# The tanh gelu of layer 1 as one ScalarE function, and two-ahead banks in the gated layer

## The chip, the core and the metric

The kernel runs on one core of a Trainium2 chip. The metric is device microseconds (us) of one execution. TensorE (PE) multiplies matrices into PSUM, ScalarE (ACT) applies activation functions, VectorE (DVE) does elementwise and reduction work, GpSimd (POOL) and SyncE (SP, which issues the DMAs) do the rest. The engines run side by side and each one executes its own instructions strictly in the order written; they meet through semaphores.

## What is computed

Four layers over an input x of 4 lanes x 256 tokens x 128 channels. Each layer does `x = x + tanh(g_xattn[l]) * attention(layernorm(x), ctx)` with 16 heads of 8 channels, then `x = x + tanh(g_ffn[l]) * experts(layernorm(x))`. The experts differ by layer. In all of them a router picks one or two of 8 experts per token, but every expert is computed for every token and weighted by its gate:

```python
# layer 0: relu, top 2.   layer 3: relu with bias, top 1.
# layer 1: top 2, and
h = gelu_new(x @ w_fc[e] + b_fc[e])       # 0.5*v*(1 + tanh(0.79788*(v + 0.044715*v**3)))
y += gate[e] * (h @ w_proj[e] + b_proj[e])    # hidden width 512
# layer 2 (gated): 8 routed experts and a shared one, hidden width 128
y += gate[e] * ((silu(x @ w1[e]) * (x @ w3[e])) @ w2[e])
```

All of it is float32, and the inputs include masks, biases and a time decay in the attention of layers 0, 1 and 3; layer 2 attends within a window of 4 tokens.

## The kernel before

One layer of one lane is a phase; there are 16 phases (phase n is layer n // 4, lane n % 4). The program on each engine is a loop over 18 **slots**. In slot n the attention of phase n (called `a`), the expert part of phase n - 2 (`f`) and the tail of the attention of phase n - 1 (`prev`) run interleaved, while the projections of phase n + 1 (`nxt`) are made in the last steps. Each slot has 10 **steps** s. So the experts of layer 0 run in slots 2 to 5, those of layer 1 in slots 6 to 9 (beside attention of layer 1 in slots 6 and 7 and of layer 2 in slots 8 and 9), those of layer 2 in slots 10 to 13 and those of layer 3 in slots 14 to 17. The order of the work is written out by hand in the four per-engine loops; no planner moves anything.

What a step s holds on PE: `max_scores(a, s)` (four matmuls into smax, whose row maxima DVE takes in `reduce_max`, line 1078), `down(f, s-1)` (the second matrix of expert s - 1, into ybank), `up(f, s+1)` (the first matrix of the next expert, into hbank, one bank for each half u), `exp_scores(a, s-2)` (scores again with the maximum subtracted, into sexp), in odd steps `turn_max` (a transpose of the maxima, which DVE's `add_max` at line 1098 adds to the queries for the next steps), and at certain steps `times_v`, `turn_sums` (step 1 for prev, 7 for a), `turn_heads` (step 2, prev) and `out_project` (step 3, prev). `max_scores(a, s)` waits for the maxima of step s - 1, and in even steps also for `add_max`. `exp_scores` has one buffer, so it waits for the exponential of the step before. `up(f, s+1)` waits until the hidden values of the same bank have been taken out.

ACT in a step: `copy_sums`/`copy_heads` where due, the hidden units of expert s + 1, then `exponentials(a, s-2)` (line 877, or 875 beside layer 2's narrow window). `copy_heads(prev)` stands at step 2, ahead of both, and waits for PE's `turn_heads`.

Layer 1's gelu before: for each half u of an expert ACT makes `pre_act` = v (two Identity passes of 128x256, line 924) and `gelu_t` = v squared (two more, line 924); DVE makes (v^2 + 1/0.044715) * v (`gelu_inner`, line 1210); ACT takes its tanh (line 936); DVE makes (tanh + 1) * v (`gelu_out`, line 1219), and the factor 0.5 sits in the gate (line 1203). The layer-3 counterpart is two Relu passes with bias per half (line 914), and layer 0's is one pass of 128x512 (line 909).

Layer 2 (gated) before: `up` writes w1's product to hbank bank 0 and w3's to bank 1, for every expert; ACT takes the tanh of half the first (line 930) as soon as it is there; DVE multiplies (`glu_hidden`, lines 1227 and 1232). The next expert's `up` waits until both have been read. The routing is a chain of tiny DVE operations: `choose_experts` (lines 1170 to 1181) and `make_gates` (lines 1189 to 1203), which in a gated slot stand in step 0 behind `reduce_max(a, 0)`.

## Time and profile before

| | |
|---|---|
| median of 3 runs | 873.36 us (869.87 to 876.31) |
| the profiled execution's own time | 869.51 us |
| its span | 867.8 us, mean granted TensorE clock 0.952 |
| busy, share of the span | PE 761.7 us (88%), DVE 597.8 (69%), ACT 439.1 (51%), POOL 100.7 (12%) |
| the chain that ended last | PE 61%, DVE 16%, ACT 10%, issue 8% |

The busy time of PE is the union of overlapping, pipelined matmuls, so even a PE with 97% busy may be waited for by nobody else. The slots are found in the timeline: DVE's addition of the experts' sum to x (line 1262) ends the experts of a phase, and its 16 starts (145.58, 193.78, 241.97, 291.18, 349.50, 409.64, 464.99, 521.63, 564.90, 613.55, 660.01, 706.19, 756.63, 803.20, 836.02 and 864.96 us) cut the span into slots.

### The profile page before, as it was taken

What the parts mean: (1) busy time and instruction counts of PE and PEld (TensorE: products, weight loads), DVE (VectorE), ACT (ScalarE), POOL (GpSimd) and SP (SyncE); (2) the same over time, 40 slices, a digit from 0 to 9 for tenths busy, and PEclk for the clock granted to TensorE, in tenths of its full rate; (3) what the DMA queues carried; (4) which work ended last, traced back from release to release, by engine and by line L of the source; (5) the groups of instructions that cost most, each with busy time, mean ns of one, the idle gap of its engine ahead of it and who ended that gap; (6) DMA issues with size and microseconds to landing.
All of it is one profiled execution on the core that took longest, in us unless ns stands there. A gap on an engine that the chain in (4) does not pass through costs nothing.

```text
span 867.8 us, 18220 instructions
## 1 busy us (share of the span) xinstructions
PE 761.7 (88%) x6290; PEld 615.0 (71%) x6320; DVE 597.8 (69%) x2468; ACT 439.1 (51%) x898; POOL 100.7 (12%) x164
## 2 busy tenths in 40 slices
PE   3567999999999798898888988889797999999997
PEld 2343687878787676676777875667565678888987
DVE  4657566666567798895896978967787875665232
ACT  1252545344445697795886863423233354545443
POOL 4757111010000000000010000101010100000000
PEclk9976999999999999998999998967899999999999
DMA  6645001000001130000000000100000000000000
GB/s 164 194 129 147 26 2 37 14 2 2 1 2 49 49 99 2 0 2 2 2 1 2 1 2 26 50 1 2 1 1 1 2 1 2 7 3 2 7 8 7
DMA packets 22154, 22.74 MB, mean 26 GB/s; under 512 B 3104, under 2 KB 15920, under 8 KB 22064
## 3 DMA queue, kind: packets, MB, share of 16 engines
q1 hardware_dynamic: 22064, 21.57, 8.9%
q8 instruction: 53, 0.87, 0.4%
q14 instruction: 37, 0.30, 0.1%
HBM read 21.04 MB, written 0.52 MB: 25 GB/s over the span
## 4 chain that ended last, share of the span: by engine, by line
PE 61%; DVE 16%; ACT 10%; issue 8%; DMA 2%; SPq 2%; POOL 1%; ACTq 0%; DVEq 0%
PE ybank L534 18%; PE hbank L534 16%; PE smax L534 10%; PE sexp L534 9%; PE cbank L534 6%; DVE smax L1078 4%; ACT gelu_t L924 4%; ACT pre_act L924 3%; DVE hidden L1219 3%; DVE acc L1248 2%; PE cbank L662 1%; DMA up_in<-in_up_w 1%; DVE row_max L1078 1%; DVE qm_stack L1098 1%; ACT probs L877 1%
## 5 line engine op out<-in xcount | busy, mean ns | idle before, releaser
L877 ACT ACTIVATE probs<-sexp 128x1024 f32<-128x1024 f32 x96 | 99.0, 1031 | 101.1 <-PE sexp L534 98.7
L534 PE MATMUL ybank<-down_a,hidden 128*128 128x128 f32 x1024 | 129.4, 279 | 1.6 <-DVE acc L1248 1.6
L534 PEld LDWEIGHTS ybank<-down_a,hidden 128*128 128x128 f32 x1024 | 119.2, 192 | 8.2 <-issue 2.3
L534 PE MATMUL hbank<-normed_hi,up_hi 128*128 128x256 f32 x384 | 116.2, 303 | 4.8 <-ACT gelu_t L924 4.1
L1078 DVE CUSTOM_DVE_ANT_0 smax<-smax,mask 128x256 f32<-128x256 f32 x224 | 88.0, 454 | 38.5 <-PE smax L534 30.9
L534 PE MATMUL hbank<-normed_lo,up_hi 128*128 128x256 f32 x384 | 107.8, 281 | 0.0
L534 PE MATMUL hbank<-normed_hi,up_lo 128*128 128x256 f32 x384 | 107.7, 281 | 0.0
L1248 DVE SCALAR_TENSOR_TENSOR acc<-ybank,gate_use,acc 128x128 f32<-128x128 f32 x224 | 67.8, 344 | 43.8 <-PE ybank L534 43.4
L534 PEld LDWEIGHTS hbank<-normed_hi,up_hi 128*128 128x128 f32 x384 | 72.5, 189 | 12.1 <-issue 8.7
L534 PE MATMUL ybank<-down_b,hidden 128*128 128x128 f32 x512 | 66.4, 284 | 7.5 <-issue 7.1
L534 PEld LDWEIGHTS hbank<-normed_lo,up_hi 128*128 128x128 f32 x384 | 72.5, 189 | 0.0
L534 PEld LDWEIGHTS hbank<-normed_hi,up_lo 128*128 128x128 f32 x384 | 72.3, 188 | 0.0
L1078 DVE DVE_READ_ACCUMULATOR2_ANT row_max<- 128x1 f32 x512 | 71.4, 139 | 0.0
L534 PE MATMUL smax<-k_stack,q_stack 32*128 32x256 f32 x480 | 63.7, 342 | 8.5 <-DVE qm_stack L1098 3.7
L914 ACT ACTIVATE hidden<-hbank,hid_bias 128x256 f32<-128x256 f32 x128 | 50.1, 475 | 41.2 <-PE hbank L534 41.2
L534 PEld LDWEIGHTS ybank<-down_b,hidden 128*128 128x128 f32 x512 | 61.5, 197 | 12.0 <-issue 11.0
L534 PEld LDWEIGHTS sexp<-qm_stack,k_stack 32*128 32x128 f32 x512 | 40.7, 196 | 40.5 <-issue 33.1
L534 PE MATMUL sexp<-qm_stack,k_stack 32*128 32x256 f32 x512 | 68.2, 346 | 0.0
L534 PE MATMUL cbank<-probs,v_cols 128*32 128x256 f32 (+1 forms) x1024 | 67.4, 383 | 0.0
L924 ACT ACTIVATE pre_act<-hbank,hid_bias 128x256 f32<-128x256 f32 x128 | 54.2, 483 | 19.4 <-DVE hidden L1219 15.3
L1078 DVE CUSTOM_DVE_ANT_0 smax<-smax,decay 128x256 f32<-128x256 f32 x128 | 50.4, 454 | 19.1 <-PE smax L534 18.8
L413 POOL TENSOR_SCALAR attn_var_eps<-attn_mean_var 128x2 f32<-128x2 f32 x16 | 3.6, 223 | 508.7 <-DVE attn_mean_var L997 508.5
(200 smaller groups left out, 1475.3 us busy)
## 6 DMA issues: line engine op xcount, KB each, us to landing
up_in<-in_up_w SPq DMA_DIRECT2D x24, 256.0 KB, 2.7
pre_act<-in_mask SPq DMA_DIRECT2D x16, 256.0 KB, 2.8
glu_w<-in_glu_w SPq DMA_DIRECT2D x3, 512.0 KB, 5.4
x<-in_x SPq DMA_DIRECT2D x4, 128.0 KB, 2.5
ctx_t<-in_ctx_t SPq DMA_DIRECT2D x4, 128.0 KB, 2.7
out<-x SPq DMA_DIRECT2D x4, 128.0 KB, 1.8
wk<-in_wk SPq DMA_DIRECT2D x1, 256.0 KB, 3.2
wv<-in_wv SPq DMA_DIRECT2D x1, 256.0 KB, 3.6
```

The costliest lines, as they stand in the source:

```text
L413: pool.tensor_scalar(ln.var_eps[:, :], ln.mean_var[:, :, 1], EPS, None, ALU.add)\
L534: return nc.tensor.matmul(o, lhs, rhs, **kw)
L662: last = nc.tensor.transpose(cbank[:, (2 * t + g) * P:(2 * t + g + 1) * P], sums[:, u, first:first + P], ident[:, :])
L877: last = act.activation(probs[:, k % PROBS, :, :, :].rearrange("p j t n -> p (j t n)"), sexp[:, :, :].rearrange("p j n -> p (j n)"), ACT.Exp)
L914: last = act.activation(hidden[:, done % 2, 2 * u + c, :], hbank[:, u, c * S:(c + 1) * S], ACT.Relu, bias=hid_bias[3][:, e, 2 * u + c:2 * ...
L924: last = act.activation(to[:, u, c, :], hbank[:, u, c * S:(c + 1) * S], func, bias=hid_bias[1][:, e, 2 * u + c:2 * u + c + 1])
L1078: last = dve.tensor_tensor_reduce(scores, scores, bias, 1.0, -3.0e38, ALU.add, ALU.max, row_max[:, 2 * s + j, t:t + 1])
L1098: dve.tensor_tensor(qm_stack[:, g % 2, :], turn_bank(n), q_stack[:, g, :].bitcast(F32), ALU.add)\
L1219: dve.scalar_tensor_tensor(out=hidden[:, done % 2, 2 * u:2 * u + 2, :], in0=gelu_t[:, u, :, :], scalar=1.0, in1=pre_act[:, u, :, :], op0=A ...
L1248: last = dve.scalar_tensor_tensor(out=o, in0=y, scalar=g, in1=o, op0=ALU.mult, op1=ALU.add)
```

## The change

In layer 1 ACT now makes the hidden values in one pass per 128x256 block with its function Gelu_apprx_tanh, bias included, straight from hbank into `hidden`; the Identity, Square and tanh passes, DVE's two operations and their semaphores are gone. Exponentials and gelu belong to different function tables of ACT, so an ACT_TABLE_LOAD stands wherever ACT goes from one to the other: 32 in the program's four layer-1 slots, 8 in each (the kernel before has one, at the start). To make them fewer, ACT does the exponential before the gelu in even steps and after it in odd ones, and PE puts `exp_scores` ahead of `up` in the even steps of layer 1.

In layer 2 both products of an expert go to one bank, chosen by the expert's parity, `up` runs two experts ahead, tanh and DVE's temporaries are doubled in the same way, `up` moves ahead of `turn_max`, and the routing chain moves from step 0 to step 1, behind `split_max` of the first maxima, with `add_max(a, 0)` between its two parts.

```diff
-                            if layer == 1 and e:
-                                pe.wait_ge(pre_ready, 2 * (EXPERTS * (n - LANES) + e - 1) + u + 1)
+                            if layer == 2 and e:
+                                pe.wait_ge(hid_ready, 2 * (done - 1))
                             else:
-                                pe.wait_ge(hid_ready, 2 * done if layer == 2 or e == 0 else 2 * (done - 1) + u + 1)
+                                pe.wait_ge(hid_ready, 2 * done if e == 0 else 2 * (done - 1) + u + 1)
                         if e == 0 and n and (n - 1) // LANES in (1, 3):
...
-                            last = mm(hbank[:, u, 0:S], (glu_w1, glu_w3)[u][:, e, :], fn.normed_t[:, :],
+                            last = mm(hbank[:, done % 2, u * S:(u + 1) * S], (glu_w1, glu_w3)[u][:, e, :], fn.normed_t[:, :],
                                       start=True, stop=True)
...
+                    layer = f // LANES if f is not None else None
+                    ahead = 2 if layer == 2 else 1
                     if f is not None:
-                        up(f, 0)
+                        for e in range(ahead):
+                            up(f, e)
                     for s in range(SLOT_STEPS):
-                        layer = f // LANES if f is not None else None
-                        more = f is not None and s + 1 < experts(layer)
+                        more = f is not None and s + ahead < experts(layer)
...
                         turn_next = a is not None and s < STEPS and s % 2
                         if turn_next and layer == 1:
                             turn_max(a, s // 2)
+                        early = layer == 1 and s % 2 == 0
+                        if early and a is not None and 2 <= s < STEPS + 2:
+                            exp_scores(a, s - 2)
                         if more and layer != 2:
                             up(f, s + 1)
...
-                        if a is not None and 2 <= s < STEPS + 2:
+                        if a is not None and 2 <= s < STEPS + 2 and not early:
                             exp_scores(a, s - 2)
                         if layer in (2, None):
                             sum_step(slot, s)
+                            if more:
+                                up(f, s + ahead)
                             if turn_next and layer == 2:
                                 turn_max(a, s // 2)
-                            if more:
-                                up(f, s + 1)
...
-                        elif layer == 3:
+                        elif layer in (1, 3):
+                            func = ACT.Gelu_apprx_tanh if layer == 1 else ACT.Relu
                             act.wait_ge(y_psum, done - 1)
                             for c in range(2):
                                 last = act.activation(hidden[:, done % 2, 2 * u + c, :], hbank[:, u, c * S:(c + 1) * S],
-                                                      ACT.Relu, bias=hid_bias[3][:, e, 2 * u + c:2 * u + c + 1])
+                                                      func, bias=hid_bias[layer][:, e, 2 * u + c:2 * u + c + 1])
                             last.then_inc(hid_ready, 1)
-                        elif u == 0:
-                            if done > experts_before(2 * LANES):
-                                act.wait_ge(hid_ready, 2 * done)
-                            act.activation(pre_act[:, 0, 0, :], hbank[:, 0, 0:S], ACT.Tanh, scale=0.5)\
+                        elif u == 1:
+                            act.wait_ge(hid_ready, 2 * (done - 1))
+                            act.activation(pre_act[:, done % 2, 0, :], hbank[:, done % 2, 0:S], ACT.Tanh, scale=0.5)\
                                .then_inc(glu_tanh, 1)
...
                         glu = f is not None and f // LANES == 2 and s <= STEPS
-                        if glu and 2 <= s and a is not None:
+                        gelu_first = f is not None and f // LANES == 1 and s % 2 == 0
+                        if (glu or gelu_first) and 2 <= s and a is not None:
                             exponentials(a, s - 2)
                         if f is not None and s + 1 < experts(f // LANES):
                             hidden_units(f, s + 1)
...
-                        if a is not None and 2 <= s and not glu:
+                        if a is not None and 2 <= s and not glu and not gelu_first:
                             exponentials(a, s - 2)
...
-                    dve.tensor_scalar(gate_use[:, :, :], gate, 0.5 if layer in (1, 2) else 1.0, None, ALU.mult)\
+                    dve.tensor_scalar(gate_use[:, :, :], gate, 0.5 if layer == 2 else 1.0, None, ALU.mult)\
...
 
                     done = experts_before(n) + e
                     dve.wait_ge(glu_tanh, done - experts_before(2 * LANES) + 1)
-                    dve.scalar_tensor_tensor(out=gelu_t[:, 0, 0, :], in0=pre_act[:, 0, 0, :], scalar=1.0,
-                                             in1=hbank[:, 0, 0:S], op0=ALU.add, op1=ALU.mult).then_inc(hid_ready, 1)
+                    dve.scalar_tensor_tensor(out=gelu_t[:, done % 2, 0, :], in0=pre_act[:, done % 2, 0, :], scalar=1.0,
+                                             in1=hbank[:, done % 2, 0:S], op0=ALU.add, op1=ALU.mult).then_inc(hid_ready, 1)
                     dve.wait_ge(hid_ready, 2 * done + 1)
-                    dve.wait_ge(up_psum, 2 * done + 2)
                     dve.wait_ge(y_psum, done - 1)
-                    dve.tensor_tensor(hidden[:, done % 2, 0, :], hbank[:, 1, 0:S], gelu_t[:, 0, 0, :], ALU.mult)\
+                    dve.tensor_tensor(hidden[:, done % 2, 0, :], hbank[:, done % 2, S:2 * S], gelu_t[:, done % 2, 0, :], ALU.mult)\
                        .then_inc(hid_ready, 1)
...
-                        if fl == 1 and 1 <= s < EXPERTS:
-                            gelu_inner(f, s)
-                        if fl == 1 and s == 0:
-                            gelu_out(f, 0)
-                        if fl == 2 and s == 0:
+                        if f is not None and fl != 2 and s == 0:
+                            make_gates(f)
+                        if fl == 2 and s == 1:
                             choose_experts(f)
-                        if f is not None and s == 0:
+                            add_max(a, 0)
                             make_gates(f)
...
-                        if fl == 1 and a is not None and s < STEPS and s % 2:
-                            add_max(a, s // 2)
-                        if fl == 1 and 1 <= s < EXPERTS:
-                            gelu_out(f, s)
-                        if fl not in (1, None) and a is not None and s < STEPS and s % 2:
+                        if fl is not None and a is not None and s < STEPS and s % 2 and (fl, s) != (2, 1):
                             add_max(a, s // 2)
```

**ACT in layer 1, from step 1 of slot 6 on.** Here `hidden<-hbank,hid_bias` is the gelu, `sums` and `heads_t` are `copy_sums` and `copy_heads` of the attention before, and `probs<-sexp` the exponential. Before:

```order
L894 ACTIVATE sums<-cbank 128x512
L924 ACTIVATE pre_act<-hbank,hid_bias 128x256 x2
L924 ACTIVATE gelu_t<-hbank,hid_bias 128x256 x2
L924 ACTIVATE pre_act<-hbank,hid_bias 128x256 x2
L924 ACTIVATE gelu_t<-hbank,hid_bias 128x256 x2
L936 ACTIVATE gelu_t<-gelu_t 128x512 x2
L898 ACTIVATE heads_t<-cbank 128x256
```

And now:

```order
L896 ACTIVATE sums<-cbank 128x512
L917 ACTIVATE hidden<-hbank,hid_bias 128x256 x4
L900 ACTIVATE heads_t<-cbank 128x256
L879 ACT_TABLE_LOAD
L879 ACTIVATE probs<-sexp 128x1024
L917 ACT_TABLE_LOAD
L917 ACTIVATE hidden<-hbank,hid_bias 128x256 x8
L879 ACT_TABLE_LOAD
L879 ACTIVATE probs<-sexp 128x1024 x2
```

Behind `heads_t` there now stand a load, an exponential and another load before the gelu of expert 3; before, the hidden units of expert 3 came directly behind it. On PE the matching move in step 2 is `exp_scores(a, 0)` from behind `turn_heads` to ahead of `up(f, 3)`. The load carries only the wait that its activation named last (`y_psum` for a gelu, `pv_done` for an exponential); the wait for the matmul's result stays on the activation, so a load can run while ACT would wait for PE.

**DVE at the start of a gated slot.** `smax,row_max` is `reduce_max`, `max_parts` is `split_max`, `qm_stack` is `add_max`, and the rows from `exp_sum` to `top_f` are `choose_experts`. Before:

```order
L1078 ISA row_max 128x1
L1170 TENSOR_REDUCE exp_sum<-exp_l 128x2
L1171 RECIPROCAL exp_inv<-exp_sum 128x2
L1172 TENSOR_TENSOR prob<-exp_l,exp_inv 128x16
L1175 TENSOR_TENSOR choice<-prob,route_bias 128x16
L1177 MAX top<-choice 128x8
L1178 MAX top<-choice 128x8
L1179 MAX_INDEX top_idx<-top,choice 128x8
L1180 MAX_INDEX top_idx<-top,choice 128x8
L1181 CAST top_f<-top_idx 128x16
L1191 TENSOR_TENSOR pick<-iota,top_f 128x16
```

And now:

```order
L1074 TENSOR_SCALAR max_parts<-row_max 128x8
L1076 SCALAR_TENSOR_TENSOR max_parts<-row_max,max_parts 128x8
L1155 TENSOR_REDUCE exp_sum<-exp_l 128x2
L1156 RECIPROCAL exp_inv<-exp_sum 128x2
L1157 TENSOR_TENSOR prob<-exp_l,exp_inv 128x16
L1160 TENSOR_TENSOR choice<-prob,route_bias 128x16
L1162 MAX top<-choice 128x8
L1163 MAX top<-choice 128x8
L1164 MAX_INDEX top_idx<-top,choice 128x8
L1165 MAX_INDEX top_idx<-top,choice 128x8
L1166 CAST top_f<-top_idx 128x16
L1083 TENSOR_TENSOR qm_stack<-smax,q_stack 128x256
```

Two rounds of `reduce_max` and the split of the maxima now come before the chain, and `add_max` comes between its parts instead of behind both and the first `add_expert`.

## Rows read from the trace of the kernel before

**Rows 1.** Slot length, busy PE, PEld, DVE, ACT, POOL, clock, DMA share, GB/s.
```profile
193.80:242.00 48.20, 47.09 (x421) 39.17 (x424) 30.69 (x141) 21.73 (x34) 5.06 (x6) 1.00 0.01 2
...
291.20:349.50 58.30, 49.75 (x436) 40.14 (x444) 49.95 (x174) 46.02 (x100) 1.85 (x4) 1.00 0.17 47
349.50:409.60 60.10, 52.34 (x432) 42.10 (x431) 49.27 (x172) 45.08 (x100) 1.85 (x4) 0.94 0.00 1
409.60:465.00 55.40, 47.71 (x456) 40.97 (x448) 46.62 (x174) 43.18 (x108) 2.69 (x6) 1.00 0.01 1
...
521.60:564.90 43.30, 36.50 (x278) 27.05 (x270) 37.40 (x164) 17.54 (x42) 2.70 (x6) 0.92 0.13 38
564.90:613.60 48.70, 44.30 (x287) 32.44 (x286) 33.77 (x158) 13.88 (x34) 2.69 (x6) 0.75 0.00 1
613.60:660.00 46.40, 39.72 (x288) 29.71 (x288) 36.62 (x159) 15.94 (x26) 2.71 (x6) 0.93 0.00 1
...
706.20:756.60 50.40, 49.61 (x461) 43.39 (x463) 30.45 (x136) 26.14 (x52) 2.70 (x6) 1.00 0.00 1
```

**Rows 2.** Costliest groups, whole span: busy us, mean ns, then idle before and releasers.
```profile
L924 ACT ACTIVATE gelu_t<-hbank,hid_bias 128x256 f32<-128x256 f32 x128 | 54.8, 496 | 0.0
L924 ACT ACTIVATE pre_act<-hbank,hid_bias 128x256 f32<-128x256 f32 x128 | 54.2, 483 | 19.4 <-DVE hidden L1219 15.3 <-PE hbank L534 4.1
L914 ACT ACTIVATE hidden<-hbank,hid_bias 128x256 f32<-128x256 f32 x128 | 50.1, 475 | 41.2 <-PE hbank L534 41.2
L1210 DVE SCALAR_TENSOR_TENSOR gelu_t<-gelu_t,pre_act 128x512 f32<-128x512 f32 x64 | 42.6, 686 | 10.0 <-ACT gelu_t L924 9.9
L1219 DVE SCALAR_TENSOR_TENSOR hidden<-gelu_t,pre_act 128x512 f32<-128x512 f32 x64 | 41.1, 683 | 0.7 <-ACT gelu_t L936 0.4
L936 ACT ACTIVATE gelu_t<-gelu_t 128x512 f32<-128x512 f32 x64 | 39.6, 669 | 7.7 <-DVE gelu_t L1210 7.5
L842 ACT ACT_TABLE_LOAD x1 | 1.3, 1283 | 8.9 <-PE smax L534 8.9
```

**Rows 3.** Timeline of PE, steps 3 and 4 of slot 4.
```profile
213.60 0.42 PE L534 MATMUL smax<-ident_r,max_parts 128*128 128x128 f32 x2
213.86 0.60 PE L534 MATMUL sexp<-mask,ident_b 128*128 128x512 bf16 x2
...
214.62 0.51 PE L534 MATMUL smax<-k_stack,q_stack 32*128 32x256 f32 x4
215.06 2.05 PE L534 MATMUL ybank<-down_a,hidden 128*128 128x128 f32 x16
216.87 0.37 PE L534 MATMUL hbank<-normed_hi,up_hi 128*128 128x256 f32 x1
...
218.45 1.07 PE L534 MATMUL cbank<-probs,v_cols 128*32 128x256 f32 x16
```

**Rows 4.** Timeline of ACT in slot 4: start, duration, [idle before <-releaser].
```profile
209.16 0.38 ACT L898 ACTIVATE heads_t<-cbank 128x256 f32<-128x256 f32 x1 [4.75 <-PE cbank L669]
...
214.94 1.02 ACT L877 ACTIVATE probs<-sexp 128x1024 f32<-128x1024 f32 x1 [0.91 <-PE sexp L534]
```

**Rows 5.** Timeline of DVE: one split round of slot 6, then the chain of slot 10.
```profile
301.50 0.42 DVE L1078 CUSTOM_DVE_ANT_0 smax<-smax,mask 128x256 f32<-128x256 f32 x1
...
303.37 0.17 DVE L1091 SCALAR_TENSOR_TENSOR max_parts<-row_max,max_parts 128x8 fp32r<-128x8 f32 x1
...
524.78 0.16 DVE L1170 TENSOR_REDUCE exp_sum<-exp_l 128x2 f32<-128x16 f32 x1
...
527.29 0.41 DVE L1227 SCALAR_TENSOR_TENSOR gelu_t<-pre_act,hbank 128x256 f32<-128x256 f32 x1
```

**Rows 6.** Timeline of PE: the gaps at step 1 of slots 10 and 12.
```profile
529.86 0.66 PE L534 MATMUL smax<-ident_r,max_parts 128*128 128x128 f32 x2 [3.29 <-DVE max_parts L1091]
...
623.70 0.52 PE L534 MATMUL smax<-ident_r,max_parts 128*128 128x128 f32 x2 [3.66 <-issue]
```

**Rows 7.** Waits of DVE in slots 10 to 13: total us, times, longest.
```profile
DVE gelu_t L1227 <- ACT pre_act L930: 21.8, 19, 2.8
```

More of the change, by code:

```diff
@@ L50 @@
 BAND = P + RIM
-GELU_A = 0.044715
-GELU_C = 0.7978845608028654
 GATE_LINKS = (12, 12, 10, 8)
@@ L955, in _ @@
                     for s in range(SLOT_STEPS):
-                        if f is not None and f // LANES == 1 and s < EXPERTS:
-                            gelu_tanh(f, s)
                         if nxt is not None and s == STEPS:
@@ L1300, in _ @@
                         choose_experts(f)
-                    if fl == 1:
-                        gelu_inner(f, 0)
                     for s in range(SLOT_STEPS):
```

30 lines of the change are left out of this document (removed).

## The prediction

> **What bounds the kernel now.** I first cut the span at the 16 ends of the expert sums and read busy time by slot [rows 1]. A slot of layer 0's experts (slot 4) takes 48.2 us with PE busy 47.1: PE is the bound. The slots of layer 1 hold the same matmuls for 58.3, 60.1, 55.4 and 56.6 us (230.4 us from 291.18 to 521.63), with PE busy about 50, ACT 43 to 46 and DVE 46 to 50. So each has 8 to 10 us in which PE does nothing, and DVE, busy 49.95 of 58.3, is full while steps run. The gated slots (43.3, 48.7, 46.4 and about as much) keep neither engine full, at a mean clock of 0.92, 0.75 and 0.93. Second, the costliest groups [rows 2]: what the gelu costs ACT and DVE, and the one price of a table load. Third, the timeline: the pieces of a PE step [rows 3, 4], and the place in a gated slot where PE stands still [rows 5, 6]. Last, DVE's waits in the gated slots [rows 7].
>
> **Layer 1: what goes.** DVE loses 42.6 + 41.1 us, 21 us a slot: 49.95 becomes about 29, as in layer 0, and it bounds nothing. ACT loses 54.8 + 54.2 + 39.6 us, 37 a slot, and gains four passes of 128x256 with bias per expert. Gelu is not in the trace; its nearest rows are Identity and Square with the same shapes (483 and 496 ns) and layer 3's Relu (475 ns, 0.39 of its own in a row of them), so I take 0.39 x 32 = 12.5 us a slot; that the function costs more per element has no row for it and none against. Eight loads of 1.283 us are 10.3. ACT comes to 46.0 - 37.2 + 12.5 + 10.3 = 31.6 us of some 50: not full, so what counts is where ACT is waited for.
>
> **The floor.** Slots 6 and 7 without any of this would be PE's: above 48.2 (slot 4, which lacks the turned gates and the bias product) and below 50.4 (slot 14, the same with bias in layer 3, whose attention has more matmuls) [rows 1]. I take 49.2. Slots 8 and 9 have the narrow window: PE busy 47.71 against 49.75, so 47.2. Sum 192.8.
>
> **Three waits that stay or come**, with PE's pieces from [rows 3]: turn_max 0.26, exp_scores 0.76, max_scores 0.44, down 1.81, up 1.58, times_v 1.1.
> (a) Step 2 to 3. ACT stands at `heads_t` until PE has turned the heads, and PE now does that behind exp_scores and up(f, 3). Then ACT runs heads 0.38, load 1.28, exponential 1.02 [rows 4], load 1.28 and two gelu passes 0.39 + 0.48: 4.8 us until bank 0 is free. PE in the meantime has max_scores, down and turn_max: 2.5 us. Then up(f, 4) waits 2.3 us. Before, ACT took heads and went on to the hidden units. Next late is nothing more: out_project and exp_scores(a, 1) follow with up.
> (b) In steps 4 and 6, exp_scores (now ahead of up) needs the exponential of the odd step before: from the end of up, the second gelu half 0.87, load 1.28, exponential 1.02, 3.2 us, against 0.76 + 0.44 + 1.81 = 3.0 on PE. About 0.3 us each, 0.6 a slot. At the slot's start one load stands ahead of the first gelu, beside times_v and up: another 0.3.
> (c) turn_max stays ahead of up in layer 1. DVE's four maxima and split take 2.04 us [rows 5] where PE has 1.81 of down: 0.3 us with hand-over, in four odd steps, about 1.0 a slot with (a) covering one; only in slots 6 and 7, since the narrow maxima are shorter.
> So slots 6 and 7 come to 49.2 + 3.2 + 1.0 = 53.4, slots 8 and 9 to 47.2 + 3.2 = 50.4: 207.6, **22.8 us less**. If the loads were all covered, 192.8 + 2 = 195, 35 less; if each of them were the whole 1.28 in the open (32), 192.8 + 2 + 41 = 236, 5 more.
>
> The sum rests on one price, the load: 1283 ns [rows 2], and that row is a load behind an idle engine. The Trainium skill's page "ScalarE: Activation LUTs", section "What ACT_TABLE_LOAD costs", puts a drain of about 1380 ns beside the same 1283, some 2.66 us for every switch to another set. By it layer 1 would gain nothing. No row here shows a drain; the sum goes by the row, and rival 2 has the other case.
>
> **The gated slots.** PE stands 3.29 and 3.66 us at turn_max of step 1 [rows 6], because DVE does the routing chain (524.78 to 527.29, 2.5 us) between the first and second round of maxima [rows 5], and the clock falls to half around each gap. Now both rounds come first; PE has up(f, 3) left for that time. What is late next is `add_max(a, 0)`, behind the chain's first 1.7 us, and then the first `add_expert`, behind its last 0.9: gaps of 1.5 and 1.0 us instead of 3.5. exp_scores(a, 0) comes about 2.3 us earlier and one `up` (1.1) is done in advance: 3.4 us a slot, if PE bounds the rest. DVE's waits for the tanh, 21.8 us in four slots [rows 7], mostly go. But DVE is busy 37.4 of 43.3 in slot 10 and 36.6 of 46.4 in slot 12, and keeps about 3.5 us of idle at a slot's end. So I take 2 for slot 10, 3 each for slots 12 and 13, and 6 for slot 11, whose clock of 0.75 over 48.7 us is 24 us at half speed, 12 us of PE work. That is 14; I take **12**, since some half-clock stretch may stay. Lower bound 2 (DVE in its order gives only what its busy time allows, 43.3 - 41), upper 22 (all slots at 41 us with the clock up).
>
> **At nothing**: the gate's factor (one DVE operation either way), the dropped mask wait (long satisfied), the doubled temporaries. No DMA and nothing of POOL or SP moves; the loads of layer 3's weights go with their slots. Layers 0 and 3 are untouched.
>
> **Sum**: 869.5 - 22.8 - 12 = 834.7 for an execution like the profiled one. It lies 3.9 us under the median of the runs; 873.4 - 34.8 = 838.6 against that. I forecast **836**.
>
> **Rivals.**
> 1. *Loads and gaps cost less.* ACT's order leaves slack I have not seen, the gated slots reach 41 us: 869.5 - 30 - 17 = 823. For it: ACT has 18 us idle a slot. Against: (a) is strict order on one engine.
> 2. *A switch costs more than its load.* Five loads a slot lie on the path (one at the start, two in (a), two in (b)). What ACT may need besides the 1283 ns, to empty itself before a load, no row shows; nothing is the least, and I take the same again as the most: 5 x 1.28 x 4 = 26 us more, 861; half of it gives 848. For it: the one row has nothing in front of the load. Against: nothing in the trace. By the page's drain of 1380 ns it would be 28 us, an estimate.
> 3. *The clock falls in the new gap.* A gap of 2.3 us in (a) is near the 3.3 after which it fell [rows 6]. A fall in each slot of layer 1, about 7 us at half (0.94 over 60.1 in slot 7), costs up to 3.6 us, and the gated slots keep theirs and win 5: 869.5 - 22.8 + 10 - 5 = 852.
> 4. *Slower.* ScalarE's switches replace DVE as layer 1's bound. The price at which it decides: 34.8 us of gain over 20 loads on the path is 1.7 us each, so a switch of 3.0 us brings the kernel to 869, and from 3.5 us it is over 1% slower; at 4 us, 835 + 20 x 2.7 = 889. The 1283 ns of the row speak against it.
> 5. That the change does nothing: the queue order shows 64 pairs of DVE passes gone from an engine that is full there, so no.
>
> **Chances.** Mine 52%, own range 827 to 846. Rival 1 17%, rival 3 14%, rival 2 12% (half of it at 855 or more), rival 4 3%, more gain than in any 2%. The range 817 to 857 leaves out rival 4, the gain beyond, and the far end of rival 2, together some 12%, and some of each case's spread. A measurement here tells 1%, 8.7 us, from no change: faster 0.92 (all but the last of rival 2, and rival 4), same 0.05, slower 0.03.
>
> **What would show it.** Right: layer-1 slots of 50 to 54 us with DVE about 29 and ACT about 32 busy; 33 table loads of 1283 ns; PE idle about 2.3 us before up(f, 4) with ACT's gelu as releaser; the first gap of a gated slot near 1.5 us. Wrong: idle time of ACT of half a microsecond or more in front of each load (rival 2); a clock below 1.00 in slots 6 to 9 (rival 3); a gelu pass longer than 0.5 us, which would add 0.39 per 0.39 to ACT and shift (a) and (b) together.

## The result

The changed kernel takes **860.7 us** (median of 4 runs, 859.5 to 863.3) against 873.9 us for the kernel before, measured beside it: a ratio of 0.986, 95% interval 0.981 to 0.990. It is faster by 13 us, about a third of the 38 that the forecast of 836 comes to beside the same kernel, and outside the range of 817 to 857. The profiled execution took 861.3 us with a span of 859.6; the prediction's sum for one like it was 834.7, so 26.6 us are to be explained.

The profile after, cut at the ends of the expert sums, slots 6 to 13. The columns are those of [rows 1].

```profile
291.80:348.80 57.00, 52.78 (x440) 42.12 (x444) 31.79 (x143) 36.64 (x61) 1.86 (x4) 0.97 0.17 47
348.80:404.60 55.80, 52.17 (x436) 42.27 (x429) 31.09 (x141) 35.72 (x60) 1.86 (x4) 0.97 0.00 1
404.60:455.70 51.10, 48.38 (x456) 41.93 (x446) 27.95 (x140) 33.47 (x68) 2.71 (x6) 1.00 0.01 2
455.70:507.90 52.20, 49.17 (x452) 43.40 (x444) 27.65 (x140) 33.27 (x67) 2.70 (x6) 0.97 0.01 2
507.90:557.30 49.40, 43.86 (x278) 32.87 (x270) 37.72 (x164) 16.22 (x42) 2.69 (x6) 0.76 0.11 33
557.30:606.70 49.40, 44.17 (x287) 32.96 (x286) 33.36 (x158) 13.14 (x34) 2.69 (x6) 0.76 0.00 1
606.70:653.60 46.90, 41.34 (x289) 31.52 (x288) 36.39 (x160) 15.21 (x26) 2.71 (x6) 0.89 0.01 1
653.60:698.00 44.40, 38.97 (x289) 29.29 (x288) 36.72 (x159) 15.48 (x27) 2.70 (x6) 0.96 0.00 1
```

Slot 4 takes 48.2 us as before. Layer 1 (slots 6 to 9) takes 216.1 us against 230.4; forecast was 207.6. DVE is busy 31.8 us in slot 6 instead of 49.95 (forecast about 29), ACT 36.6 (forecast 31.6): both have more to do than was forecast, and neither is full. The gated slots (10 to 13) take **190.0 us against 184.6**, where 12 us less was forecast; their clock is 0.76, 0.76, 0.89 and 0.96 against 0.92, 0.75, 0.93 and 0.93. So 8.5 us of the miss lie in layer 1 and 17.4 in the gated slots (the forecast put them at 172.6); the remaining 0.7 lies elsewhere in the span.

**What the gelu and the loads cost.** Two groups of the costliest ones, over the whole span (layer 3's Relu has the same line as the gelu):

```profile
L917 ACT ACTIVATE hidden<-hbank,hid_bias 128x256 f32<-128x256 f32 x256 | 100.8, 475 | 68.7 <-PE hbank L531 68.5
L917 ACT ACT_TABLE_LOAD x16 | 20.5, 1283 | 0.3
```

256 passes, half of them Relu and half gelu, have a mean of 475 ns, the number of Relu alone in [rows 2]: gelu costs per element what Relu costs. The 16 loads ahead of a gelu take 1283 ns each and have 0.3 us of idle time before them in all.

**The stall (a).** Timelines of ACT and of PE in slot 6, from the turned heads on (start, duration, and the idle time before with its releaser):

```profile
308.28 0.39 ACT L900 ACTIVATE heads_t<-cbank 128x256 f32<-128x256 f32 x1 [4.69 <-PE cbank L666]
308.69 1.28 ACT L879 ACT_TABLE_LOAD   x1
309.98 1.02 ACT L879 ACTIVATE probs<-sexp 128x1024 f32<-128x1024 f32 x1
311.02 1.28 ACT L917 ACT_TABLE_LOAD   x1
312.32 1.57 ACT L917 ACTIVATE hidden<-hbank,hid_bias 128x256 f32<-128x256 f32 x4
```
```profile
308.61 2.05 PE L531 MATMUL ybank<-down_b,hidden 128*128 128x128 f32 x16
310.93 0.41 PE L531 MATMUL smax<-ident_r,max_parts 128*128 128x128 f32 x2 [0.26 <-DVE max_parts L1076]
313.30 0.36 PE L531 MATMUL hbank<-normed_hi,up_hi 128*128 128x256 f32 x1 [1.96 <-ACT hidden L917]
```

ACT's chain runs without a hole: copy, load, exponential, load, gelu, each starting 0.01 to 0.02 us after the one before has ended. No drain is to be seen, so the sum by the Trainium skill's figure (page "ScalarE: Activation LUTs", section "What ACT_TABLE_LOAD costs", 1380 ns beside the load) is refuted here by the 1.31 us between the end of the copy and the start of the exponential. PE stands 0.26 us for the maxima (wait (c)) and 1.96 for bank 0, forecast 2.3.

**What was not forecast: the clock.** PE's clock behind that gap, and behind the gap in slot 10:

```profile
314.50:317.90 3.40, 3.40 (x19) 2.28 (x19) 0.57 (x2) 2.90 (x6) 0.00 (x0) 0.51 0.02 5
519.30:539.80 20.50, 19.89 (x91) 14.36 (x91) 13.57 (x60) 6.08 (x17) 1.76 (x4) 0.50 0.14 40
```

Columns again as in [rows 1]. At 0.50 the engine has the lower of its two levels, 1.2 instead of 2.4 GHz. It is there for 3.4 us in slots 6, 7 and 9, from the end of (a) or a microsecond behind it, and for 20.5 us in slot 10, in which PE was busy 19.9. Summed over slots 10 to 13 the stretches at half clock are 61.4 us; before they were 44.3 (both also follow from the slots' lengths and clocks). What that does shows in the four slots taken as one, before and after:

```profile
521.63:706.19 184.56, 159.99 (x1134) 118.32 (x1127) 144.63 (x635) 63.56 (x129) 10.79 (x24) 0.88 0.03 10
507.93:697.96 190.03, 168.28 (x1134) 126.59 (x1127) 144.14 (x636) 60.02 (x129) 10.79 (x24) 0.84 0.03 9
```

PE's idle time fell from 24.6 to 21.7 us. Its busy time rose by 8.3 us for the same 1134 matmuls.

**The gated gap.** PE in slot 10, step 1:

```profile
514.50 0.41 PE L531 MATMUL smax<-ident_r,max_parts 128*128 128x128 f32 x2
516.54 0.50 PE L531 MATMUL smax<-k_stack,q_stack 32*128 32x256 f32 x4 [1.64 <-DVE qm_stack L1083]
518.05 0.68 PE L531 MATMUL ybank<-glu_w,hidden 128*128 128x128 f32 x4 [1.00 <-DVE acc L1214]
...
519.16 0.77 PE L531 MATMUL sexp<-qm_stack,k_stack 32*128 32x256 f32 x4
...
528.85 0.80 PE L531 MATMUL smax<-k_stack,q_stack 32*128 32x256 f32 x4 [0.61 <-DVE qm_stack L1083]
```

The 3.29 us of [rows 6] are now 1.64 and 1.00, close to the 1.5 and 1.0 of the prediction, and exp_scores comes 1.9 us earlier in the slot (forecast 2.3). Yet the clock falls as it starts. The last row is a gap at a place where the kernel before had none. It is one of many; PE's longest waits in slots 10 to 13 (total, times, longest), first before, then after:

```profile
PE smax L534 <- issue: 11.4, 8, 3.7
PE smax L534 <- DVE max_parts L1091: 8.8, 6, 3.3
```
```profile
PE smax L531 <- DVE qm_stack L1083: 14.4, 16, 1.7
```

`turn_max` → DVE's `add_max` → `max_scores` is a hand-over to DVE and back. Before, `up` (1.1 us) stood between `turn_max` and `max_scores` on PE and covered it. The change puts `up` ahead of `turn_max`. That opened the waits for `qm_stack`, and shortened those for the maxima (`max_parts` and the four long ones called `issue`) ahead of `turn_max`: a wait has mostly changed its place.

### The profile page after: what moved, and what is told of

Read it like the earlier page. It is cut to its first block, busy times and chain, and to the rows that moved or that the text cites. A ratio compares the mean times of both kernels' runs of the same rounds, so it can differ in the third digit from the quotient of the medians.

```text
span 859.6 us, 17893 instructions
## 1 busy us (share of the span) xinstructions
PE 777.3 (90%) x6320; PEld 626.6 (73%) x6320; DVE 524.4 (61%) x2340; ACT 398.0 (46%) x738; POOL 100.8 (12%) x164
## 4 chain that ended last, share of the span: by engine, by line
PE 75%; DVE 11%; issue 5%; ACT 4%; DMA 2%; SPq 2%; POOL 1%; DVEq 0%; ACTq 0%
PE hbank L531 22%; PE ybank L531 21%; PE sexp L531 11%; PE smax L531 11%; PE cbank L531 7%; DVE smax L1063 3%; DMA up_in<-in_up_w 1%; DVE qm_stack L1083 1%; PE cbank L659 1%; ACT hidden L917 1%; DVE row_max L1063 1%; SPq L363 1%; DVE acc L1216 1%; DVE q_lo L1004 1%; DMA pre_act<-in_mask 1%
## 5 line engine op out<-in xcount | busy, mean ns | idle before, releaser
L917 ACT ACTIVATE hidden<-hbank,hid_bias 128x256 f32<-128x256 f32 x256 | 100.8, 475 | 68.7 <-PE hbank L531 68.5
L1063 DVE CUSTOM_DVE_ANT_0 smax<-smax,mask 128x256 f32<-128x256 f32 x224 | 88.3, 456 | 61.4 <-PE smax L531 54.5
L531 PEld LDWEIGHTS sexp<-qm_stack,k_stack 32*128 32x128 f32 x512 | 42.6, 205 | 41.8 <-issue 35.1
L531 PE MATMUL sexp<-qm_stack,k_stack 32*128 32x256 f32 x512 | 70.8, 358 | 0.0
L531 PEld LDWEIGHTS smax<-k_stack,q_stack 32*128 32x128 f32 x480 | 39.7, 197 | 39.4 <-issue 34.4
L531 PEld LDWEIGHTS ybank<-down_b,hidden 128*128 128x128 f32 x512 | 59.7, 192 | 3.9 <-issue 0.2
L1063 DVE CUSTOM_DVE_ANT_0 smax<-smax,decay 128x256 f32<-128x256 f32 x128 | 50.4, 456 | 19.5 <-PE smax L531 18.9
```

Of the source, the lines that this page charges most:

```text
L531: return nc.tensor.matmul(o, lhs, rhs, **kw)
L917: last = act.activation(hidden[:, done % 2, 2 * u + c, :], hbank[:, u, c * S:(c + 1) * S], func, bias=hid_bias[layer][:, e, 2 * u + c:2 * ...
L1063: last = dve.tensor_tensor_reduce(scores, scores, bias, 1.0, -3.0e38, ALU.add, ALU.max, row_max[:, 2 * s + j, t:t + 1])
```

## The experiments

Theories after the result. **T1**: layer 1 does what was forecast, less three small terms and the clock. **T2**: in the gated slots the edits save PE's time, but the clock gives it back. **T3** (rival): the gated edits are worth little in themselves; what those slots cost is the half clock, before as after. **T4** (rival): the loads' alternation is what costs layer 1, and ACT should not have been asked to do it.

"Layer 1 / gated" below are the sums of slots 6 to 9 and 10 to 13 in the one profile of each kernel; before 230.4 / 184.6, after 216.1 / 190.0. The ratios are to the kernel before as measured beside each run, whose median was 870.4 to 871.5 us there and 873.9 in the result. So the ratios compare the kernels, and the times in us are 2 to 4 us lower than they would be beside the result's. The expectations were written in us; where one missed by more than that, it is said.

### 1 and 2: each half of the change alone

Layer 1 only; the gated slots as they were:

```diff
-                    ahead = 2 if layer == 2 else 1
+                    ahead = 1
...
-                            last = mm(hbank[:, done % 2, u * S:(u + 1) * S], (glu_w1, glu_w3)[u][:, e, :], fn.normed_t[:, :],
+                            last = mm(hbank[:, u, 0:S], (glu_w1, glu_w3)[u][:, e, :], fn.normed_t[:, :],
...
-                        if fl == 2 and s == 1:
+                        if fl == 2 and s == 0:
                             choose_experts(f)
-                            add_max(a, 0)
+                        if f is not None and s == 0:
                             make_gates(f)
```

with `turn_max` ahead of `up` again, and the waits, the tanh and DVE's temporaries as before. The other kernel has those gated lines and layer 1 as before.

> The change in layer 1 alone; the gated layer as in the kernel before. Theory A (layer 1 gains some 14 us, the gated part loses some 5 of it): about 859 - 5 = 854 to 856 us, slots 6 to 9 together near 216 us and slots 10 to 13 near 185. Rival B (the gated slots are slow only because layer 1 hands them a different alignment with the clock's own grid, not because of their own edits): about 861, slots 10 to 13 near 190 here too.

> The change in the gated layer alone; layer 1 with DVE's gelu as before. Theory A: slots 10 to 13 near 190 us instead of 184.6, the whole 873 + 5 = 878, layer 1 at 230. Rival B: no slower than before, 869 to 874, since the routing chain's gap is shorter by 1 us in each slot.

Measured: layer 1 only 857.2 us, ratio 0.985 (0.981 to 0.989), 212.2 / 184.3; gated only 867.9 us, ratio 0.995 (0.991 to 0.999), 233.8 / 181.8. Layer 1 alone is the whole gain: the whole change has 0.986. Its four slots all ran at full clock in the profile although (a) is in each of them, so 212.2 is what the edits give and 3.9 of the 216.1 were the clock. The gated part alone gains 0.5% (0.1 to 0.9%), where the forecast's 12 us were 1.4%; that theory A's loss of 5 us did not come speaks against edits that slow these slots by themselves. What half clock can do to a slot that nobody touched, slot 12 of the first kernel, shows in its window:

```profile
587.60:639.30 51.70, 45.51 (x287) 33.71 (x287) 36.84 (x159) 15.97 (x26) 2.69 (x6) 0.80 0.00 1
```

51.7 us for the work that takes 46.4 in [rows 1]; 20.5 us of it are at half clock, where the same program had 6.8. A gated slot's length in one profile tells little as long as its clock varies.

### 3: `turn_max` ahead of `up` again in the gated slots

```diff
+                            if turn_next and layer == 2:
+                                turn_max(a, s // 2)
                             if more:
                                 up(f, s + ahead)
-                            if turn_next and layer == 2:
-                                turn_max(a, s // 2)
```

> The whole change, but in gated slots PE does turn_max ahead of up, as before. Theory A (part of the gated loss is the hand-over turn_max, add_max, max_scores, which up no longer covers: PE waited 14.4 us in 16 places for qm_stack, 12 of them new): PE's wait for qm_stack falls from 14.4 to about 6 us and the time by 4 to 8 us, to 853 to 857. Rival C (the loss is the half clock alone, 61 us of it in these slots): the same time within 2 us, the wait for qm_stack turning into another.

Measured: 850.8 us, ratio 0.977 (0.970 to 0.984), 213.5 / 179.8. PE's wait for `qm_stack` in the gated slots:

```profile
PE smax L531 <- DVE qm_stack L1083: 5.8, 8, 1.1
```

The kernel has 0.977 where the change has 0.986, some 8 us less, and each of its four executions (844.0 to 854.5 us) is below each of the change's (859.5 to 863.3). The wait for `qm_stack` has fallen from 14.4 to 5.8 us, as theory A said. But two others have grown, to

```profile
PE smax L531 <- issue: 3.8, 5, 1.2
PE smax L531 <- DVE max_parts L1076: 2.6, 4, 0.8
```

and the four gated slots taken as one show where the 10.2 us between 190.0 and 179.8 lie:

```profile
505.20:685.00 179.80, 160.28 (x1133) 119.05 (x1126) 144.47 (x635) 60.04 (x129) 10.77 (x24) 0.89 0.04 10
```

PE's idle time is 19.5 us instead of 21.7, which is 2.2 us; its busy time is 160.3 instead of 168.3, which is 8.0 us and is the clock (about 41 us at half instead of 61.4). The move of `up` was a loss, but by way of the clock more than of the waits. The mean granted clock says the same in all executions: 0.941 to 0.944 in the four of the change, 0.950 to 0.964 in these four. Why this order of the work keeps the clock up longer is not shown.

### 4 and 9: the gaps filled with matmuls of no use

The changed kernel with 7 matmuls (128x512 bf16, their result overwritten by the next scores) ahead of `max_scores` of step 2 and 4 behind it, and the kernel **before** with 15 of them ahead of `turn_max` of step 1. The second kernel's edit (the first has the same `filler`):

```diff
+                def filler(n, count):
+                    pe.wait_ge(exp_done, STEPS * n)
+                    for i in range(count):
+                        mm(sexp[:, i % 2, :], ident_b[:, :], mask[0][0][:, :, :].rearrange("p t n -> p (t n)"),
+                           start=True, stop=True, skip_group_check=True)
...
                             if turn_next and layer == 2:
+                                if s == 1:
+                                    filler(a, 15)
                                 turn_max(a, s // 2)
```

> The whole change, with 7 matmuls of 128x512 bf16 (about 0.21 us each at full clock) in the gap ahead of max_scores of step 2 in each gated slot, and 4 behind it; they write the score bank that exp_scores(a, 0) clears next, so nothing is lost. Theory A (the clock falls because PE stands still there, and a gated slot then stays at half for up to 24 us): granted clock near 1.00 in slots 10 to 13, each of them 42 to 45 us, the time 8 to 14 us less, 847 to 853. Rival D (what the clock looks at in these slots is their thin work in general, not the gap): clock still 0.8 to 0.9 and the time the same or up to 2 us more.

> The kernel before, with 15 matmuls of 128x512 bf16 put into PE's gap of 3.3 to 3.7 us ahead of turn_max in step 1 of each gated slot; nothing of the change. Theory A (the clock falls in that gap, in the kernel before as in the changed one, and hides what the gated edits bring): clock near 1.00 in slots 10 to 13, which then take 42 to 44 us each instead of 43.3 to 48.6, the whole 856 to 862. Set against the changed kernel's slots at full clock (39.7, 42.5 and 43.0 us in slots 11 to 13 of the run with filled gaps) this gives what the gated edits are worth at equal clock: the forecast had 3 us a slot. Rival F: the clock falls all the same, 868 to 872.

Measured: the change with filled gaps 840.0 us, ratio 0.963 (0.958 to 0.968), 214.9 / 172.8; before with filled gaps 852.8 us, ratio **0.980 (0.973 to 0.986)**, 229.1 / 168.2. Both are faster than their theories' 847 to 853 and 856 to 862 us; the first kernel's slot 10 kept the clock at 0.78, against its theory. Slots 10 to 13, first of the filled kernel before, then of the filled change:

```profile
518.90:559.70 40.80, 37.19 (x291) 26.73 (x285) 37.13 (x164) 17.47 (x42) 2.70 (x6) 1.00 0.13 40
559.70:599.40 39.70, 37.31 (x302) 26.89 (x301) 33.14 (x158) 13.78 (x34) 2.69 (x6) 1.00 0.01 2
599.40:643.00 43.60, 39.86 (x303) 28.85 (x302) 36.45 (x159) 15.82 (x26) 2.71 (x6) 1.00 0.00 1
643.00:687.00 44.00, 40.56 (x303) 28.91 (x302) 36.69 (x158) 16.24 (x28) 2.70 (x6) 1.00 0.01 1
```
```profile
505.90:553.50 47.60, 44.66 (x286) 32.78 (x279) 37.60 (x165) 16.32 (x42) 2.69 (x6) 0.78 0.11 34
553.50:593.20 39.70, 36.92 (x299) 27.20 (x298) 33.05 (x157) 13.13 (x34) 2.70 (x6) 1.00 0.01 1
593.20:635.70 42.50, 39.39 (x299) 28.86 (x298) 36.34 (x159) 15.17 (x26) 2.70 (x6) 1.00 0.00 1
635.70:678.70 43.00, 40.02 (x300) 28.90 (x298) 36.73 (x158) 15.49 (x28) 2.70 (x6) 1.00 0.01 2
```

This decides between T2 and T3. PE did more work and the kernel before became 2% faster: its four gated slots take 168.2 instead of 184.6 us, because the clock is 1.00 in all of them. And at equal clock the change's slots 11, 12 and 13 take 39.7, 42.5 and 43.0 against 39.7, 43.6 and 44.0: its gated edits are worth 0, 1.1 and 1.0 us, not 3 each. T3 holds. The change still has `up` ahead of `turn_max` there. The tenth kernel below has them the other way round, and its slots 11 to 13, at full clock too, are

```profile
541.57:580.83 39.26, 36.02 (x295) 26.37 (x295) 33.10 (x158) 13.25 (x34) 2.69 (x6) 1.00 0.01 2
580.83:623.58 42.75, 38.78 (x298) 28.35 (x297) 36.37 (x159) 15.20 (x26) 2.70 (x6) 1.00 0.00 1
623.58:666.74 43.16, 39.31 (x298) 28.34 (x297) 36.72 (x159) 15.47 (x27) 2.70 (x6) 1.00 0.01 2
```

125.2 us in all, as in the filled change: with the clock up the order of `up` and `turn_max` made no difference. The Trainium skill (page "TensorE: Matmul & The Clock Gate", section "HAM oscillation — how this bites in real kernels") tells that idle gaps between bursts of matmuls bring the clock down; these two runs show it and its price, 16 us in four slots in which PE was already busy 87% of the time (slots 10 to 12 of [rows 1]).

### 5, 6 and 7: what the loads cost in layer 1

Relu in place of the gelu in layer 1, which needs no loads (the kernel then computes another function); the heads copied behind the hidden units of step 3; and no alternation, the gelu of every step first and the exponential behind it with a load to each side:

```diff
-                            func = ACT.Gelu_apprx_tanh if layer == 1 else ACT.Relu
+                            func = ACT.Relu if layer == 1 else ACT.Relu
```
```diff
-                        if prev is not None and s == 2:
+                        heads_late = f is not None and f // LANES == 1
+                        if prev is not None and s == 2 and not heads_late:
                             copy_heads(prev)
...
                             hidden_units(f, s + 1)
+                        if s == 2 and heads_late:
+                            copy_heads(prev)
```
```diff
-                        early = layer == 1 and s % 2 == 0
+                        early = False
...
-                        gelu_first = f is not None and f // LANES == 1 and s % 2 == 0
+                        gelu_first = False
```

> The whole change with Relu in place of the tanh gelu, so layer 1 computes another function and ACT needs no table load in it; everything else stands. Theory A (the loads cost layer 1 only what lies on the path at the slot's start, at the heads copy and before exp_scores: 0.4 + 2.0 + 0.5 us in a slot, and the clock falls that the 2 us gap brings): slots 6 to 9 from 216 to about 202 to 206 us, the whole 847 to 852 against 860.7. Rival E (layer 1 is held by something other than the loads, PE's own floor): under 3 us less.

> The whole change, but in layer 1 ACT copies the heads of the attention before (copy_heads) behind the gelu of expert 3 instead of ahead of the exponential and both loads. Theory A: the 1.96 us that PE waits for bank 0 in step 3 goes from each layer-1 slot, with it the clock's fall there; slots 6 to 9 from 216 to about 207, the whole 850 to 854. Rival E: PE then waits as long for heads_t at out_project, the time stays at 859 to 862.

> The whole change without the alternation: in layer 1 ACT always does the gelu ahead of the exponential and PE exp_scores behind up, as in layer 0; 10 loads a slot instead of 8. From the sum: ACT then needs 1.28 + 1.5 + 1.28 + 1.0 = 5.1 us in each of steps 2 to 6 where PE has 4.9, but the heads copy no longer has two loads behind it and exp_scores runs side by side with max_scores again (0.2 us a step). Theory A: slots 6 to 9 between 213 and 222, the whole 858 to 867. Rival (the alternation carries layer 1's gain): 10 us or more slower, over 870.

Measured: no loads 838.3 us, ratio 0.961 (0.954 to 0.967), 200.0 / 181.6; heads late 841.2 us, 0.963 (0.957 to 0.970), 203.5 / 183.0; no alternation 840.1 us, 0.964 (0.958 to 0.970), 200.4 / 186.3. All three are faster by 8 us or more than any theory of theirs allowed, in part because the gated slots, which no edit here touched, came out shorter than the 190.0 of the change. Layer 1 without loads, then without alternation, its four slots taken as one:

```profile
295.40:495.50 200.10, 196.10 (x1751) 165.58 (x1760) 118.54 (x562) 96.33 (x222) 9.10 (x20) 1.00 0.05 15
292.10:492.50 200.40, 190.34 (x1752) 161.48 (x1757) 118.44 (x562) 148.63 (x260) 9.12 (x20) 1.00 0.05 15
```

At full clock the loads and their order cost 212.2 - 200.0 = 12.2 us in layer 1, 3.1 a slot; forecast 3.2, from (a) and (b). With the heads late the stall is gone, PE's wait for the gelu in slots 6 to 9 falls from 8.8 us to

```profile
PE hbank L531 <- ACT hidden L917: 0.7, 2, 0.4
```

and the layer takes 8.7 us less than 212.2: 2.2 a slot for (a), forecast 2.3. The surprise is the last one, forecast at 858 to 867 us. Without the alternation there are ten loads in a slot instead of eight, ACT is busy 39.0 us in slot 6 instead of 36.6, and the layer is as fast as without any load (200.4 against 200.0). Its largest new wait is PE's for the sums:

```profile
PE cbank L659 <- ACT sums L896: 4.6, 4, 1.6
```

The equality does not mean that its forty loads cost nothing. PE is idle 10.1 us in these four slots, and 4.0 without loads; but it is busy 190.3 us instead of 196.1, at least in part because exp_scores is back beside max_scores, which the kernel without loads did not have. So an estimate from the idle time is that the loads cost some 6 us, 1.5 a slot of the 12.8 that ten of them take, and the old order on PE gives as much back. No run has both that order and no loads, so this split is read from busy and idle time and not measured by itself. The alternation saves two loads a slot; for that it puts an exponential with its two loads between the copy of the heads and the gelu that PE needs next, and makes PE's work longer. T4 is right in its first half only: the alternation costs 11.8 us, but ACT could be asked to do the gelu.

### 8, 10 and 11: combined

Eight: heads late, `turn_max` ahead of `up` in the gated slots and, in layer 1, behind `down` and `up` as in layer 0, 5 and 4 matmuls in the gaps. Ten: the same without alternation in place of the late heads. Eleven: eight's layer 1, the gated slots as in the kernel before with the 15 matmuls of run 9. The layer-1 edit common to all:

```diff
-                        if turn_next and layer == 1:
+                        if False:
                             turn_max(a, s // 2)
...
-                            if turn_next and layer != 1:
+                            if turn_next:
                                 turn_max(a, s // 2)
```

> The whole change with four edits together: turn_max ahead of up in gated slots, 5 and 4 filler matmuls in their first gaps, the heads copy behind the gelu of expert 3, and turn_max behind up in layer 1 (as in layer 0). Theory A: the gains of the first two overlap with that of the filler seen alone (840.0), and layer 1 gives some 9 to 12 more: 826 to 833 us. If the parts stand in each other's way, 836 to 842.

> As the combined kernel, but with the alternation taken out instead of the heads copy moved: gelu always ahead of the exponential, exp_scores behind up, turn_max behind up in layer 1, turn_max ahead of up and 5 and 4 filler matmuls in gated slots. Layer 1 took 200.4 us without the alternation and 200.2 in the combined kernel, and turn_max behind up takes about 1 us a slot from slots 6 and 7; against it ACT is full to 5.1 us a step. Theory A: 822 to 828, level with the combined kernel. If ACT is the bound by then, 829 to 834.

> The layer-1 part with its heads copied late and the maxima turned late, the gated slots as in the kernel before, with 15 matmuls of no use in the pause of step 1. Theory A (the gated edits are worth about nothing once the clock stays up): layer 1 at 200 us as in the combined kernel, the gated slots at 168 us with the clock at 1.00 as in the filled kernel before, so 367 to 369 us for the eight slots against 371.8, and 821 to 825 us in all: as fast as the combined kernel (825.7) or up to 4 us faster. Theory B (the gated edits are worth 3 us a slot, as forecast): without them the gated slots need 8 us or more over the combined kernel's 171.6, and the kernel 834 us. Theory C (the faster layer-1 slots before it change the clock of the gated slots, so filling does not hold there): slot 10 falls to 0.8 and takes 47 us, 829 us.

Measured: 825.7 us, ratio 0.947 (0.943 to 0.952), 200.2 / 171.6; 829.1 us, 0.952 (0.947 to 0.957), 205.3 / 167.9; **823.9 us, 0.945 (0.943 to 0.948)**, 200.2 / 168.1. Slot 10 of the eleventh, and of the eighth:

```profile
491.90:532.70 40.80, 37.17 (x293) 26.67 (x285) 37.14 (x164) 17.50 (x42) 2.70 (x6) 1.00 0.14 40
```
```profile
491.80:536.70 44.90, 40.08 (x286) 29.08 (x279) 37.62 (x165) 16.32 (x42) 2.70 (x6) 0.89 0.13 36
```

From the sixth to the eighth kernel slots 6 and 7 go from 53.5 and 52.4 to 51.7 and 50.8: `turn_max` ahead of `up` cost 1.8 and 1.7 us there, forecast 1.0. Slots 8 and 9 keep their 49.0 and 48.6 within 0.1, as forecast for the narrow maxima. The tenth missed its expectation in layer 1: with `turn_max` late and no alternation PE waits 7.1 us for the sums in the four slots instead of 4.6, in slots 8 and 9 the clock falls (to 0.97) behind the 1.9 us of that wait, and the two edits do not add. The eleventh, without one of the gated edits, is as fast as the eighth or faster (the medians differ by 1.8 us, the intervals overlap) and runs at full clock in every slot from 3 to 17. That is the plainest form of T3: once the clock is kept up, the gated half of the change brings nothing that the whole kernel's time shows.

## Why the prediction was wrong

**The terms of layer 1** (slots 6 to 9, at full clock, us):

| term | forecast | measured | from |
|---|---|---|---|
| floor | 192.8 | 196.5 | no loads 200.0, less (c) |
| (a) and (b) | 12.8 | 12.2 | layer 1 only less no loads |
| (c) | 2.0 | 3.5 | sixth to eighth kernel, slots 6 and 7 |
| sum at full clock | 207.6 | 212.2 | layer 1 only |
| half clock in the new gap | 0 | 3.9 | 216.1 of the change |

- *DVE stops being the bound, ACT's gelu costs what Relu does, a load is 1283 ns and nothing more*: right in what it led to. The step on which the whole sum rested, and rivals 2 and 4 with it, is settled by the timeline and by the fifth run. The busy times left over were put too low, DVE's by 2.9 us and ACT's by 5 in slot 6; neither engine was full, so the time did not depend on it.
- *Waits (a) and (b)*: right in mechanism and place, and (a) in size. (b) was put at 0.3 us each where its own terms give 0.2 (3.2 against 3.0); its waits at exp_scores and at the slot's start came to 2.5 us in the four slots, forecast 3.6. That (a) was avoidable was not asked; each of two edits of a few lines takes it away.
- *"I take 49.2"*, the floor, is mis-sized by 3.7 us in four slots. Two parts of it are seen. The end of a slot, from the last `down` to the end of the sum, is 8.36 us in layer 1 and 6.70 in layer 0: the turned gates and the bias product cost 1.7 us, for which the 49.2 had added 1.0. And moving exp_scores ahead of `up` parted it from max_scores. In slot 4 of the kernel before [rows 3] the 32-row products of the two overlap: those of exp_scores, in the row below, run until 214.89, and max_scores starts at 214.62, 0.76 us after the start of exp_scores.

```profile
214.39 0.50 PE L534 MATMUL sexp<-qm_stack,k_stack 32*128 32x256 f32 x4
```

In slot 6 of the change `up` stands behind it:

```profile
305.39 0.59 PE L531 MATMUL sexp<-mask,ident_b 128*128 128x512 bf16 x2
305.91 0.50 PE L531 MATMUL sexp<-qm_stack,k_stack 32*128 32x256 f32 x4
306.35 0.39 PE L531 MATMUL hbank<-normed_hi,up_hi 128*128 128x256 f32 x1
```

0.96 us, 0.20 more, in each even step from the second on. That is some 3 us in the four slots; the kernel without alternation, where PE is busy 5.8 us less than without loads, bears it out. With the 0.7 a slot of the first part it is more than the 3.7 us missing, so 48.2 was a little more than the rest needed. The prediction priced a moved block by its length beside its old neighbour.
- *(c), 1.0 a slot*, was 1.8 and 1.7.
- *Rival 3, a fall of the clock in (a)*, had 14% and "up to 3.6 us" a slot. It came in three slots of four and cost 3.9 in all. The same gap of 1.96 to 2.10 us was followed by a fall in none of four slots of the first run, one of the third and two of the fourth: 6 of 16 with the change's three. The kernel before had shown it already: PE waits 1.98 to 2.12 us for the sums once in each of slots 6 to 9, and in slots 7 and 9 the clock falls there. In slot 9:

```profile
509.31 0.66 PE L662 MATMUL cbank<-ident,sums 128*128 128x128 f32 x4 [2.11 <-ACT sums L894]
511.30:514.70 3.40, 3.40 (x18) 3.40 (x18) 0.82 (x3) 0.84 (x3) 0.00 (x0) 0.51 0.00 0
```

  So a pause of (a)'s own length had a precedent; the rival measured itself against the 3.3 us of the gated slots.

**The gated slots: the step "I take 12" failed**, by 17.4 us: PE's idle time fell by only 2.8 us, and its busy time rose by 8.3 at half clock. It failed in three places.
1. *"6 for slot 11, whose clock of 0.75 over 48.7 us is 24 us at half speed."* The prediction read that the clock falls around each gap, and took the gap's length for what decides it. It shortened the gap from 3.3 to 1.6 and 1.0 us, and slot 10 then spent 20.5 us at half clock (and 3.4 more at its end) instead of 6.8, slot 11 its 23.9 as before. The gaps that remained were enough. "Some half-clock stretch may stay" had 2 us against it; half clock was the largest cost in these slots, 16 us in the kernel before by the ninth run.
2. *"3.4 us a slot, if PE bounds the rest."* It doesn't: at equal clock the edits are worth 0 to 1.1 us. The likely reason, which no run tests by itself, is DVE: the routing chain is 2.5 us of its work wherever it stands, and at full clock it is busy 37 of slot 10's 41 us. Its idle time was not looked at step by step.
3. *"one `up` (1.1) is done in advance"* was counted as a gain alone. The same move opened the hand-over of the maxima: 14.4 us of waits for `qm_stack` where there had been none. Most of that was waited for before at `turn_max`, so it added little idle time; what it cost came by way of the clock. The third run, with the order turned back, has 8.0 us less busy and 2.2 us less idle time in these slots. The prediction's rule for (a), to ask what PE does while the other engine works, was not applied to `up` and `turn_max`.

**What stays open.** Why the clock of slot 10 falls in the fourth and eighth kernels and not in the ninth and eleventh. The fall comes right behind a gap of about 1.0 us, and all four kernels have such a gap:

```profile
515.67 0.48 PE L531 MATMUL smax<-ident_r,max_parts 128*128 128x128 f32 x2 [1.01 <-DVE max_parts L1089]
```

in the eighth, behind which the clock is at half for about 10 us (0.89 over 44.9 us), and the same wait of the eleventh with nothing behind it:

```profile
515.00 0.41 PE L531 MATMUL smax<-ident_r,max_parts 128*128 128x128 f32 x2 [1.01 <-DVE max_parts L1085]
```

Nor did a run show why the clock stays at half for 3.4 us in layer 1 and for over 20 in some gated slots, in the kernel before and the first run too.

## What to carry to other kernels

- Where a profile shows the clock below 1.00 in a stage whose PE is nearly always busy, try matmuls of no use in its largest gap first: it is one edit, it prices the clock by itself (here 16 us of 185), and every other edit of that stage is measured cleanly only afterwards. Here the order of two steps was worth 8 us with the clock falling and nothing with it up.
- What a function table's load costs is the wait of whoever needs ACT's next result, not its 1.28 us. Place each load behind what another engine needs next: eight badly placed loads and their order cost 12.2 us in four slots, ten a slot in plain order about 6 by the idle time.
- When a block moves, ask what it covered at its old place, not only what it releases at the new one. And add up an engine's idle time over all its waits: one that vanishes may only have changed its place.

## What the runs showed of the hardware

- The granted clock fell to half at pauses of PE of 2.0 to 2.1 us (6 times in 16), around two of 1.6 and 1.0 us in a row, and in two kernels behind one of 1.0 us, which two others had without a fall. It then stayed at half for 3.4 us in layer 1 of the changed kernel and for 20.5 and 23.9 us in two of its gated slots, with PE busy 97% of the first.
- Fifteen matmuls whose results nobody reads, in each of four slots, made a kernel 2% faster.
- Gelu in its tanh form takes 475 ns for 128x256 with a bias, as Relu does. A table load takes 1283 ns, with 0.01 to 0.02 us to either side in the sequence shown.
- Products on 32 rows of two different blocks overlapped where they were issued one behind the other: 0.76 us from the start of exp_scores to the start of the next block, against 0.96 with a 128-row block behind it.
